# Tap transform of the rows stage: three rounded products on split taps, dealt out between conv1 and the row transform

## What was changed

The taps of pairs 1 to 7 are split in SBUF before their transform: VectorE copies them rounded to a high part (one buffer for all pairs), and GpSimd subtracts to leave the low part in place of the raw taps. The transform matrix is split once on VectorE in the setup. Each transform of 224 columns is then three fp32r products instead of one fp32 product. The five groups of pair 0 stay as they were. The taps are loaded and split in chunks of three and two groups. TensorE no longer does a pair's five groups in one block: one group follows conv1 of the first batch, two that of the second, one the first half of the row transform, one its second half; ScalarE and VectorE follow that order.

```diff
+OCHUNKS = (slice(0, 3), slice(3, OSTEP))
...
+    taps_low_in = [over(f"taps_low_{i}", taps_at + i * 4 * OSTEP * D, [P, OSTEP, D], F32R) for i in range(2)]
+    taps_high_in = sb("taps_high", [P, OSTEP, D], F32R)
+    tdft_parts = [sb(f"tap_dft_{part}", [P, FREQ_ROWS * OPACK], F32R) for part in ("high", "low")]
...
@@ -218,6 +236,19 @@
         return range(q * OSTEP, min((q + 1) * OSTEP, OGROUPS))
+    def chunks(q):
+        return [range(len(groups(q)))[cut] for cut in OCHUNKS if len(groups(q)[cut])]
+    def chunks_until(q):
+        return sum(len(chunks(p)) for p in range(1, q))
+    def tap_turns(q):
+        of = groups(q)
+        return of[0:1], of[1:3], of[3:4], of[4:]
     def sums(k):
         return f_banks[k][:].rearrange("p (b r w) -> p b r w", b=2, r=FREQ_ROWS)
...
@@ -243,11 +274,13 @@
             cols = slice((q % 2) * 2 * P, (q % 2 + 1) * 2 * P)
             sp.dma_start(x[q % 2][:], xT[q // 2][:, :, cols].rearrange("k p c -> p k c")).then_inc(s_x[q % 2], 16)
-        def load_taps(q, first=0):
-            if q >= 2:
-                sp.wait_ge(s_tm, groups(q - 2)[-1] + 1)
-            sp.dma_start(taps_in[q % 2][:, first:len(groups(q))], taps[:, groups(q)[first]:groups(q)[-1] + 1]).then_inc(s_taps[q % 2], 16)
+        def load_taps(q):
+            for n, part in enumerate(chunks(q)):
+                if q >= 2:
+                    sp.wait_ge(s_tm, groups(q - 2)[part[-1]] + 1)
+                sp.dma_start(taps_in[q % 2][:, part[0]:part[-1] + 1],
+                             taps[:, groups(q)[part[0]]:groups(q)[part[-1]] + 1]).then_inc(s_taps[q % 2][n], 16)
         sp.dma_start(tdft[:], tap_dft).then_inc(s_tdft, 16)
         sp.dma_start(taps_in[0][:, 0:OFIRST], taps[:, 0:OFIRST]).then_inc(s_taps_first, 16)
...
@@ -281,10 +314,20 @@
             pool.tensor_tensor(bn[:, to], bn[:, of], bn[:, other], op).then_inc(s_bn, 1)
             pool.wait_ge(s_bn, n + 1)
+        def taps_in_low(q):
+            for n, part in enumerate(chunks(q)):
+                pool.wait_ge(s_ih, chunks_until(q) + n + 1)
+                cut = slice(part[0], part[-1] + 1)
+                pool.tensor_tensor(taps_low_in[q % 2][:, cut], taps_in[q % 2][:, cut], taps_high_in[:, cut].bitcast(F32),
+                                   ALU.subtract).then_inc(s_il, 1)
         for q in range(PAIRS):
             pool.wait_ge(s_xh, q + 1)
             pool.tensor_tensor(xp[q % 2][1][:], x[q % 2][:], xp[q % 2][0][:].bitcast(F32), ALU.subtract).then_inc(s_xl, 1)
+            if q >= 1:
+                taps_in_low(q)
     def scalar(act):
         def x_high(q):
...
@@ -315,11 +359,13 @@
             if q + 2 < PAIRS:
                 x_high(q + 2)
             if q + 1 < PAIRS:
-                h_high(q + 1)
-                taps_high(groups(q + 1))
-            if q + 1 < PAIRS:
+                turns = tap_turns(q + 1)
+                for b in range(2):
+                    h_high(q + 1, (b,))
+                    taps_high(turns[b])
                 for k in range(KT):
                     spectrum(act, q, k)
+                    taps_high(turns[2 + k])
     def vector(dve):
         def taps_low(of):
...
@@ -354,12 +400,26 @@
         dve.wait_ge(s_w, 7 + KT)
         chain = rounded_parts(dve, (s_w, 7 + KT), w[0][:], w[1][:], w_raw[:])
         assert chain[1] == CONV1_SPLIT
+        dve.wait_ge(s_tdft, 16)
+        chain = rounded_parts(dve, chain, tdft_parts[0][:], tdft_parts[1][:], tdft[:])
+        assert chain[1] == TAPS_SPLIT
         dve.wait_ge(s_dft, 16)
         chain = rounded_parts(dve, chain, dft[0][:], dft[1][:], dft_raw[:])
         assert chain[1] == SETUP
-        def h_low(q):
-            for b in range(2 * q, 2 * q + 2):
+        def taps_in_high(q, n):
+            if n < len(chunks(q)):
+                part = chunks(q)[n]
+                dve.wait_ge(s_taps[q % 2][n], 16 * (q // 2 + (1 if q % 2 or n == 0 else 0)))
+                if q >= 2:
+                    dve.wait_ge(s_tm, groups(q - 1)[part[-1]] + 1)
+                cut = slice(part[0], part[-1] + 1)
+                dve.tensor_copy(taps_high_in[:, cut], taps_in[q % 2][:, cut]).then_inc(s_ih, 1)
+        def h_low(q, batches=range(2)):
+            for b in batches:
+                b += 2 * q
                 dve.wait_ge(s_hh, b + 1)
                 dve.tensor_copy(s_nodes[:, b, :], c_banks[b % 3][:, D:W_OUT])
                 dve.scalar_tensor_tensor(hp[q % 2][1][:, b % 2, :], c_banks[b % 3][:, 0:D], 0.0,
...
@@ -367,15 +427,25 @@
         taps_low(groups(0)[OFIRST:])
         h_low(0)
+        for n in range(len(OCHUNKS)):
+            taps_in_high(1, n)
         for q in range(1, PAIRS):
-            h_low(q)
-            taps_low(groups(q))
+            turns = tap_turns(q)
+            for b in range(2):
+                h_low(q, (b,))
+                taps_low(turns[b])
+            for n in range(2):
+                if q + 1 < PAIRS:
+                    taps_in_high(q + 1, n)
+                if n == 0:
+                    taps_low(turns[2])
+                    taps_low(turns[3])
     def tensor(pe):
-        def conv1(q):
+        def conv1(q, batches=range(2)):
             i = q % 2
             pe.wait_ge(s_xl, q + 1)
-            for b in range(2):
+            for b in batches:
                 wait(pe, s_hl, 2 * q + b - 2)
                 to = c_banks[(2 * q + b) % 3][:, 0:W_OUT]
...
@@ -389,19 +459,25 @@
         def taps_of(q, of):
             for g in of:
+                at = g - groups(q)[0]
                 wait(pe, s_tl, g - TAP_BANKS + 1)
+                if q >= 1:
+                    pe.wait_ge(s_il, chunks_until(q) + sum(part[0] <= at for part in chunks(q)))
                 for k in range(KT):
                     rows = slice(k * FREQ_ROWS, (k + 1) * FREQ_ROWS)
-                    mm = nc.tensor.matmul(transformed(g)[:, rows], taps_in[q % 2][:, g - groups(q)[0], k * P:(k + 1) * P],
-                                          tdft[:], start=True, stop=True)
+                    cut = slice(k * P, (k + 1) * P)
+                    high, low = taps_high_in[:, at, cut], taps_low_in[q % 2][:, at, cut]
+                    terms = [(taps_in[0][:, at, cut], tdft)] if q == 0 else [(high, tdft_parts[0]), (high, tdft_parts[1]), (low, tdft_parts[0])]
+                    for n, (l, r) in enumerate(terms):
+                        mm = nc.tensor.matmul(transformed(g)[:, rows], l, r[:], start=n == 0, stop=n == len(terms) - 1)
                 mm.then_inc(s_tm, 1)
-        def dft_of(q):
+        def dft_of(q, halves=range(KT)):
             i = q % 2
             pe.wait_ge(s_hl, 2 * (q + 1))
             if q == 0:
                 pe.wait_ge(s_w, SETUP)
-            for k in range(KT):
+            for k in halves:
                 if q >= 1:
                     pe.wait_ge(s_s, KT * (q - 1) + k + 1)
...
@@ -422,16 +498,23 @@
         for n in range(2 * KT):
             mm = nc.tensor.matmul(b_bank[:, n * P:(n + 1) * P], all_ones[:], diag[:, n * P:(n + 1) * P], start=True, stop=True)
         mm.then_inc(s_bc, 1)
-        pe.wait_ge(s_taps[0], 16)
+        pe.wait_ge(s_taps[0][0], 16)
         taps_of(0, groups(0)[OFIRST:])
         pe.wait_ge(s_w, CONV1_SPLIT)
         conv1(0)
         for q in range(PAIRS):
-            if q + 1 < PAIRS:
-                conv1(q + 1)
-                pe.wait_ge(s_taps[(q + 1) % 2], 16 * ((q + 1) // 2 + 1))
-                taps_of(q + 1, groups(q + 1))
-            dft_of(q)
+            if q + 1 == PAIRS:
+                dft_of(q)
+                break
+            if q == 0:
+                pe.wait_ge(s_w, TAPS_SPLIT)
+            turns = tap_turns(q + 1)
+            for b in range(2):
+                conv1(q + 1, (b,))
+                taps_of(q + 1, turns[b])
+            for k in range(KT):
+                dft_of(q, (k,))
+                taps_of(q + 1, turns[2 + k])
     return RowsStage(sync, gpsimd, scalar, vector, tensor, spectrum, sums, s_f, s_s, s_tm, s_th, s_tl)
```

More of the change, by code:

```diff
@@ L50 @@
 CONV1_SPLIT = 11
-SETUP = 13
+TAPS_SPLIT = 13
+SETUP = 15
 SE_COLS = 4
@@ L167, in sb, with over @@
         return memory("tr_" + name, shape, dt)
+    def over(name, offset, shape, dt):
+        return nc.alloc_sbuf_tensor_at("tr_" + name, shape, dt, offset=offset)
     def sem(name):
         return ctx.enter_context(nc.semaphore("tr_" + name))
-    w_raw = sb("conv1_raw", [P, KT, W_OUT])
-    w = [sb(f"conv1_{part}", [P, KT, W_OUT], F32R) for part in ("high", "low")]
+    w_at = upper.free[0][0]
+    w = [sb(f"conv1_{part}", [P, KT, W_OUT], F32R) for part in ("low", "high")][::-1]
+    w_raw = over("conv1_raw", w_at, [P, KT, W_OUT], F32)
     x = [sb(f"x_{i}", [P, KT, 2 * P]) for i in range(2)]
@@ L178, in rows_and_taps @@
     bn = sb("bn1", [P, 6, KT])
-    ident = sb("identity", [P, P])
-    diag = sb("diagonals", [P, 2 * D])
     bias = sb("bn1_shift", [P, W_OUT], F32R)
-    all_ones = sb("all_ones", [P, P])
-    tdft = sb("tap_dft", [P, FREQ_ROWS * OPACK])
+    taps_at = lower.free[0][0]
```

(23 more changed lines are left out.)

## The computation

```python
xc = jnp.transpose(x, (0, 2, 1))                       # x: 128 batches, 128 nodes, 256 channels
h = jax.nn.relu(_bn(_conv1d(xc, conv1_w, 0), ...))     # conv1: 256x256, kernel 1
h = _bn(_conv1d(h, conv2_w, 8), ...)                   # conv2: 256x256, 17 taps
x_conv = jnp.transpose(jax.nn.relu(h + xc), (0, 2, 1))
# then a neighbour sum, GRU gates, layer norm, and a graph layer with layer norm
```

## Where the time went without the edit

| what | before |
|---|---|
| median of 3 runs | 285.98 us (284.91 to 286.74) |
| profiled execution: time, span | 284.94 us, 283.1 us |
| busy in the span: PE, DVE, ACT, POOL | 93%, 69%, 52%, 26% |
| 20 to 60 us, per 5 us: PE busy; ACT; DVE; POOL | 5.00; 3.56 to 3.99; 2.52 to 3.67; 0.00 to 1.27 |
| ScalarE rounding of one tap group, mean | 584 ns |
| granted TensorE clock, 0 to 80 us | 1.00 of full speed |

### Profiler output for the unedited kernel

One profiled execution on the slowest core, in us unless ns is written; L12 is line 12 of the kernel. 1 busy time (PEld: TensorE's weight loads), 2 busy tenths in 40 slices (PEclk: granted clock), 3 DMA queues, 4 the chain that ended last, 5 costly groups with the idle time before them and its releaser, 6 DMA issues.

```text
span 283.1 us, 4030 instructions; the slowest of 8 cores (280.4 to 283.1 us)
## 1 busy us (share of the span) xinstructions
PE 262.4 (93%) x1454; PEld 228.6 (81%) x1454; DVE 194.9 (69%) x416; ACT 146.7 (52%) x261; POOL 74.9 (26%) x94
## 2 busy tenths in 40 slices
PE   8599999999999999879999899999999999999940
PEld 8499999997888888857888688888888888888930
DVE  2855566543538765935855789677999859974993
ACT  2467777775347655425747242846433672224352
POOL 2131111101658443100000026100092100560462
PEclk9999999999999999999999999999999999999975
DMA  5764444103777361275400130310500300012004
GB/s 109 233 164 135 130 133 130 37 2 93 230 228 234 137 216 42 82 182 150 131 18 0 14 136 0 93 57 0 141 12 0 111 2 0 1 38 76 1 0 148
DMA packets 17784, 25.82 MB, mean 91 GB/s; under 512 B 1892, under 2 KB 11748, under 8 KB 17764
## 3 DMA queue, kind: packets, MB, share of 16 engines
q1 hardware_dynamic: 17764, 25.57, 30.7%
HBM read 19.27 MB, written 6.29 MB: 90 GB/s over the span
## 4 chain that ended last, share of the span: by engine, by line
PE 76%; DVE 7%; DMA 6%; ACT 4%; POOL 2%; issue 2%; SPq 2%; POOLq 0%; DVEq 0%; ACTq 0%
PE gl_gate L1357 26%; PE gl_work L1357 13%; PE gl_gate L1395 10%; PE gl_work L395 6%; PE gl_work L410 4%; PE gl_work L1395 3%; PE gl_gate L395 3%; PE gl_gate L385 3%; DMA tr_x<-xT 2%; DMA gl_spectra_in<-products_f 2%; PE gl_work L385 2%; PE gl_work L1432 1%; DVE gl_x L1311 1%; DMA products_f<-yf_out 1%; POOL gl_n L793 1%
## 5 line engine op out<-in xcount | busy, mean ns | idle before, releaser
L812 POOL TENSOR_TENSOR gl_rstd<-gl_moments,gl_eps 128x4 f32<-128x4 f32 (+1 forms) x5 | 2.1, 429 | 95.5 <-DVE gl_moments L1246 95.5
L650 POOL TENSOR_TENSOR hf_low<-spectra,hf_high 128x512 fp32r<-128x512 f32 x14 | 19.3, 1383 | 26.6 <-ACT hf_high L833 26.5
L395 PE MATMUL gl_work<-tr_tap_dft,tr_taps 128*128 128x224 f32 x96 | 21.3, 357 | 2.7 <-DMA tr_taps<-taps 2.7
L395 PEld LDWEIGHTS gl_work<-tr_tap_dft,tr_taps 128*128 128x128 f32 x96 | 17.2, 189 | 3.8 <-DMA tr_taps<-taps 2.9
L287 POOL TENSOR_TENSOR tr_x_low<-tr_x,tr_x_high 128x512 fp32r<-128x512 f32 x8 | 10.4, 1299 | 37.4 <-ACT tr_x_high L294 37.4
L1357 PE MATMUL gl_gate<-gl_xc_high,w_ih_high 128*128 128x512 f32 (+1 forms) x46 | 17.6, 382 | 0.9 <-DVE gl_xc_low L1130 0.9
L328 DVE TENSOR_TENSOR taps_spectrum_low<-gl_work,taps_spectrum_high 128x448 fp32r<-128x448 f32 x24 | 15.0, 625 | 4.7 <-ACT taps_spectrum_high L299 3.3
L1357 PE MATMUL gl_gate<-x_high,w_hh_high 128*128 128x512 f32 (+1 forms) x46 | 17.9, 388 | 0.0
L1357 PE MATMUL gl_gate<-gl_nmp_high,w_ih_high 128*128 128x512 f32 (+1 forms) x46 | 17.8, 386 | 0.0
L833 ACT ACTIVATE hf_high<-spectra 128x512 fp32r<-128x512 f32 x14 | 8.8, 631 | 17.0 <-PE gl_gate L1395 17.0
L1357 PE MATMUL gl_gate<-x_low,w_hh_high 128*128 128x512 f32 (+1 forms) x46 | 17.6, 382 | 0.0
(11 more groups left out here) (304 smaller groups left out, 821.2 us busy)
## 6 DMA issues: line engine op xcount, KB each, us to landing
products_f<-yf_out SPq DMA_DIRECT2D x16, 256.0 KB, 2.3
gl_spectra_in<-products_f SPq DMA_DIRECT2D x8, 512.0 KB, 4.4
tr_taps<-taps SPq DMA_DIRECT2D x6, 640.0 KB, 4.4
tr_x<-xT SPq DMA_DIRECT2D x8, 256.0 KB, 4.8
x<-xT SPq DMA_DIRECT2D x4, 512.0 KB, 4.1
w_ih_raw<-w_ihT SPq DMA_DIRECT2D x4, 384.0 KB, 3.7
out<-gl_res SPq DMA_DIRECT2D x3, 512.0 KB, 3.4
adj<-adjT SPq DMA_DIRECT2D x4, 256.0 KB, 4.0
```

The costliest lines, as they stand in the source:

```text
L395: mm = nc.tensor.matmul(transformed(g)[:, rows], taps_in[q % 2][:, g - groups(q)[0], k * P:(k + 1) * P], tdft[:], start=True, stop=True)
L650: engine.tensor_tensor(hf[f % 2][1], spectra[:, :, 2 * f:2 * f + 2, :], hf[f % 2][0].bitcast(F32), ALU.subtract).then_inc(done, 1)
```

## A guess before measuring

TensorE never idles in the rows stage, so its own work and new waits set the end. Terms of +2.0 and −1.5 us made it about half a microsecond slower: 286.3 us, range 283.2 to 289.3.

## Timing with the edit

New time over old: 1.0141, so slower.

The changed kernel takes 289.79 us (median of 4 runs, 289.42 to 291.06) beside 285.82 us for the kernel before on the same chip: a ratio of 1.0141, 95% interval 1.0100 to 1.0182.

What follows compares the result with a forecast made beforehand.

Steps and rivals of the forecast that it cites:

- this wait: Once, in pair 1: TensorE wants the first split taps near 17.1 us, gets them at 19.8, and stalls 2.7 us.
- the pair loop: Every pair: the single high-part buffer delays the next pair's first chunk, so the loop closes in 6.7 us, not 6.3.
- The prices: Operations in the loop: 0.105 to 0.11 us per 224-column product, 1.9 for GpSimd's subtraction, 0.62 for VectorE's copy.
- The short last pair: Last pair of the rows stage: claimed to gain 0.5 us more, beyond the five pairs' gain of about 1 us.
- +2.0 for pair 1: Pair 1, once: a stall of 2.7 us for its first split taps, less 0.7 won back in that pair.
- cheaper products: Tap groups of pair 1: six fp32r matmuls make a group 0.65 us instead of 0.73, winning back 0.7 us.
- −1.5 for the rest: Pairs after pair 1: five gain about 1 us in all, the short last pair 0.5 more.
- nothing behind the stage changes: After the rows stage: everything was claimed to be unchanged.
- The rival that the forecast gave for the slow side: Pair loop: VectorE's copies and GpSimd's subtractions block each other, loop 7.2 us, time near 290; slower by over 1%: 0.25.

## Review

### Why the prediction was wrong

**The main cause.** The kernel became 4 us slower because the first split of taps, for pair 1, is made while TensorE waits for it. With that one pair left on its single fp32 product and all else as changed, the kernel took 285.56 us, a ratio of 0.9977 (0.9940 to 1.0015) to the kernel before, where the change took 289.79 and 289.64 us. On the slowest core TensorE stands for 4.39 us and then runs at half clock, and pair 1 takes 14.08 us instead of 7.11; the later pairs give back about 1 us. How the loss divides between the wait and the half clock is not shown.

**The step that failed.** The prediction named this wait and sized it at 2.7 us, by letting VectorE begin the copy at 17.28 us, when it ended the low part of pair 0's conv1 (h_low) in the slowest core of before. In the change the copy began at 18.64 us on the slowest core, and the wait was 4.1 to 4.5 us on seven of eight cores; in a second profile of the same kernel it was so on four, and 2.6 us on the other four. What was left out: VectorE's setup meets GpSimd's two subtractions for x. On the slowest core a subtraction of 0.70 us took 1.70 and a cast of 0.30 took 1.38, each beginning just after one of GpSimd's operations and ending 0.1 to 0.6 us after it. Over both profiles the wait is 4.1 to 4.5 us on all eleven cores with two such stretches, and 2.6 us, as forecast, on all five with one. The split of the transform matrix, 0.6 us of VectorE that the forecast did not count, lies in the same row of work: on the slowest core VectorE has no pause from 12.26 to 18.72 us.

In the kernel before such stretches are already there on five of eight cores (a cast of 1.36 us on two of them), but no copy hung on VectorE there; TensorE's largest wait for h_low is 0.85 us, on one core. The forecast read its start times from a single core without such a stretch. With GpSimd's second subtraction put after VectorE's setup, the cast fell to 0.29 us and the wait to 1.6 to 2.4 us. That kernel still took 289.37 us: conv1 then waited 0.7 to 0.9 us for x on seven cores, and of the 1.1 to 2.2 us by which its first stage was shorter on the mean of the cores the time shows 0.3 to 0.4. Where the rest went is not shown.

The Trainium skill ("SBUF — State Buffer", section "Who interferes with whom") says that VectorE and GpSimd share a pair of ports, and that whoever starts first keeps it for its whole instruction while the other is blocked; it names copies and casts, and operations with two inputs in SBUF. By that rule VectorE stands for what is left of GpSimd's operation when its own begins, and the trace agrees: 1.14 and 1.24 us were left, and the two operations were 1.00 and 1.08 us longer.

**Right in kind: the pair loop.** The prediction closed a pair's loop through the drain, ScalarE, VectorE, the copy and GpSimd, at 6.7 us against 6.94 before, with 6.3 for TensorE alone and about 1 us gained in five pairs. (The terms as written add to 3.9 and 2.8 us, not 4.0 and 2.75; the loop is 6.7 either way.) Measured: 6.90 us where the loop closes and 6.82 on the mean of the five, 0.9 us gained on the slowest core and 0.7 on the mean of the cores, and 6.45 for TensorE alone when the later pairs go without GpSimd's subtraction. Such a kernel took 287.76 us, so about 2 us of what the products could have brought is held back by that loop. The prices were close: 0.11 us from one 224-column product to the next, 1.86 us for GpSimd's 768 columns, 0.55 us for the copy. The short last pair, set at 0.5 us gained, gave 0.2.

**Not foreseen: the clock, and its price stays open.** The prediction put nothing behind the wait. After it TensorE ran at 1.2 GHz until about 27.5 us on the slowest core. With 32 matmuls in the wait the clock stayed at 2.4 GHz; the first stage became 2.0 and 1.1 us shorter on the mean of the cores, each time against a profile of the change; over all runs of the second time the mean span became 0.8 us shorter, and the time 0.2 us (289.44 against 289.64). A price of 3 us is not seen in the time. But on five of the eight cores in the second of these profiles the matmuls outlasted the wait and held the first tap product back by 1 to 2 us themselves, so 0.2 us is no measure of the clock alone.

**The sum.** It was set at +2.0 for pair 1 (the wait, less 0.7 for cheaper products) and −1.5 for the rest. In the two profiles of the change pair 1 took 5.9 and 4.7 us longer than before on the mean of the cores, of which the wait is 4.1 and 3.5. The five pairs behind it gave back 0.7 us, the last 0.2 and the start 0.1 to 0.2, so the first stage is 4.8 and 3.7 us longer, beside 4.0 and 4.3 us in the time. That nothing behind the stage changes held: 216.6 us before and 216.7 after. The rival that the forecast gave for the slow side, near 290 us, has the right engines, but they held each other up in the setup, once, and not in every pair: its time came out by luck.

### What to carry to other kernels

Work that is prepared ahead in the steady state still has a first time, and there the consumer waits for the whole chain: leave the first piece as it was, or price its chain with the queues of that moment. Read a start time from all cores and not from one, above all where two engines that can block each other have work at once. A wait removed by moving work is gone only if nobody waits for the moved work.

### What the runs showed of the hardware

A VectorE cast of 128x256 took 0.29 us alone and 1.38 us beside a GpSimd subtraction of 1.36. In the two profiles of the change all 27 VectorE operations of the setup that took over 1.2 us began within a GpSimd subtraction and ended 0.1 to 0.6 us after it. fp32r products of 224 columns follow each other in 0.11 us, so six take 0.66 us, where the two fp32 products before took 0.73. TensorE's clock fell to 1.2 GHz after 4.4 us of standing on this chip, and also after most of 128 to 130 us in a filled run. Matmuls whose result nobody uses kept it at 2.4 GHz through the wait; the time of the slowest core was then 0.2 us less, with the fill too long on five of eight cores.
